# A decoder layer on one core: probabilities of four query blocks turned in pairs, against zero-padded copies of v

**Profile.** How to read it: one execution, slowest core, us unless ns; L and a number is a source line. 1 busy time by engine, 2 the same in 40 slices (tenths; PEclk the granted TensorE clock), 3 DMA queues, 4 the chain that set the end, 5 groups by cost and what they waited for, 6 DMA issues and landing times.

```text
span 576.7 us, 22355 instructions
## 1 busy us (share of the span) xinstructions
PE 524.5 (91%) x8180; PEld 449.3 (78%) x8180; DVE 444.2 (77%) x2842; ACT 413.6 (72%) x1004; POOL 349.8 (61%) x358
## 2 busy tenths in 40 slices
PE   4857678999999999999999999999999999999953
PEld 3545557888888888888888888888888888888841
DVE  2798979778889987998899878989899899413114
ACT  3888878766767678768867777778776778567541
POOL 2578556974647565656566654757465746486762
PEclk9878799999999999999999999999999999999985
DMA  7354432000100010000200010002001000000000
GB/s 212 133 167 128 162 116 58 21 3 1 40 19 5 3 35 8 21 3 3 76 20 4 2 59 3 3 3 75 4 3 40 1 21 3 3 1 19 2 18 18
DMA packets 21949, 21.85 MB, mean 38 GB/s; under 512 B 1872, under 2 KB 19792, under 8 KB 21840
## 3 DMA queue, kind: packets, MB, share of 16 engines
q1 hardware_dynamic: 21840, 20.42, 11.4%
HBM read 18.32 MB, written 2.10 MB: 35 GB/s over the span
## 4 chain that ended last, share of the span: by engine, by line
PE 75%; ACT 4%; issue 4%; POOL 3%; DVE 2%; POOLq 0%; ACTq 0%; DVEq 0%
PE ps_o L871 27%; PE ps_z L855 26%; PE ps_misc L750 6%; PE ps_pt L818 5%; PE ps_s L798 4%; PE ps_misc L828 3%; PE ps_misc L733 2%; PE ps_misc L758 2%; POOL h_lo L526 2%; ACT h_raw L674 1%; POOL acc L547 1%; ACT x L580 0%; PE ps_s L807 0%; POOL rstd L565 0%; DVE t L993 0%
## 5 line engine op out<-in xcount | busy, mean ns | idle before, releaser
L526 POOL TENSOR_TENSOR h_lo<-h_raw,h_hi 128x512 f16<-128x512 f32 x128 | 149.2, 1166 | 129.6 <-ACT h_raw L674 128.7
L871 PE MATMUL ps_o<-w_hi,h_lo 128*128 128x256 f16 x512 | 139.7, 273 | 3.4 <-POOL h_lo L526 3.4
L855 PE MATMUL ps_z<-x1t_hi,w_lo 128*128 128x256 f16 x512 | 139.9, 273 | 1.1 <-DVE x1t_lo L1019 1.1
L855 PE MATMUL ps_z<-x1t_lo,w_hi 128*128 128x256 f16 x512 | 139.6, 273 | 0.0
L871 PE MATMUL ps_o<-w_hi,h_hi 128*128 128x256 f16 x512 | 139.6, 273 | 0.0
L871 PE MATMUL ps_o<-w_lo,h_hi 128*128 128x256 f16 x512 | 139.6, 273 | 0.0
L855 PE MATMUL ps_z<-x1t_hi,w_hi 128*128 128x256 f16 x512 | 139.6, 273 | 0.0
L670 ACT ACTIVATE h_hi<-ps_z 128x512 f16<-128x512 f32 x128 | 75.6, 591 | 53.8 <-PE ps_z L855 53.8
L963 DVE MATCH_REPLACE8 taken<-next,taken 128x64 f32<-128x64 f32 (+4 forms) x480 | 110.7, 243 | 0.7 <-issue 0.7
L547 POOL TENSOR_TENSOR acc<-go_sb,acc 128x512 f32<-128x512 f32 x56 | 71.2, 1272 | 32.4 <-ACT go_sb L684 32.4
L958 DVE MAX8 next<-taken 128x8 f32<-128x64 f32 (+4 forms) x480 | 85.4, 245 | 0.0
(11 more groups left out here) (138 smaller groups left out, 991.2 us busy)
## 6 DMA issues: line engine op xcount, KB each, us to landing
w_raw<-in_w1t SPq DMA_DIRECT2D x8, 512.0 KB, 3.9
w_raw<-in_w2t SPq DMA_DIRECT2D x8, 512.0 KB, 5.0
xt_sb<-in_xt SPq DMA_DIRECT2D x8, 256.0 KB, 3.1
x_sb<-in_x SPq DMA_DIRECT2D x8, 256.0 KB, 3.5
xa_sb<-in_xt SPq DMA_DIRECT2D x7, 256.0 KB, 3.4
out<-out_sb SPq DMA_DIRECT2D x7, 256.0 KB, 2.5
ctx_sb<-in_ctx_w SPq DMA_DIRECT2D x8, 128.0 KB, 3.4
itok_sb<-in_itok SPq DMA_DIRECT2D x8, 128.0 KB, 2.9
```

Of the source, the lines that this page charges most:

```text
L526: nc.gpsimd.tensor_tensor(h_lo[:, e % 2, 2 * z:2 * z + 2, :], h_raw[:, z, :, :], h_hi[:, e % 2, 2 * z:2 * z + 2, :], ALU.subtract)\
L855: last = pe.matmul(ps_z[z][:, d * UT:(d + 1) * UT], w[:, e, c, at:at + P], x[:, c, :], start=n == 0, stop=n == len(terms) - 1)
L871: last = pe.matmul(ps_o[e % 2][:, b * D:(b + 1) * D], h[:, e % 2, c, b * SEQ:(b + 1) * SEQ], w[:, e, c, :], start=n == 0, stop=n == len(te ...
```

**Starting point.**

| | before |
|---|---|
| timed executions | 577.14, 581.07, 575.81 us; median 577.14 us |
| profiled execution | 578.48 us, span 576.7 us |
| granted TensorE clock, mean | 0.964 of full speed |
| TensorE matmul busy | 524.5 us, 91% of the span |
| VectorE | 444.2 us, 77% |
| ScalarE | 413.6 us, 72% |
| GpSimd | 349.8 us, 61% |
| chain that ended last | TensorE 75%, ScalarE 4%, issue 4%, GpSimd 3%, VectorE 2% |

**Computes.**

```python
# attention, 16 heads of 16, causal; of each row the 32 largest scores are kept
scores = einsum('bhqd,bhkd->bhqk', q, k) / 4;  scores[causal] = -inf
vals, idx = top_k(scores, 32);  attn = softmax(scores kept at idx, else -inf)
x = layernorm(x + (attn @ v) @ Wo.T + bo)
# experts: D 256, hidden 512, 8 experts
h = relu(einsum('edi,bsi->bsed', proj_in, x));  o = einsum('eid,bsed->bsei', proj_out, h)
gate = einsum('bks,bkse->bse', ctx_512, one_hot(itok, 8))
x = layernorm(x + einsum('bsei,bse->bsi', o, gate))
# ffn: Hadamard, 4-bit activations, ternary weights
xh = x @ H;  scale = max|xh| / 7;  xq = clip(round(xh / scale), -8, 7) * scale
x = layernorm(x + xq @ ternary(weight).T)
```

**Change tried.** The four shorter query blocks (0 to 3) lie in p_sb 64 columns each, so a transpose of 128 columns takes two of them: the even one comes to partitions 0 to 63, the odd one to 64 to 127. The first half of a tile thus has two transposes and an eviction of 128x256, where it had four and one of 64x512. The products with v take zero-padded copies of v for these blocks (v on the lower 64 partitions and zeros above, or the other way round), which two DMAs on SyncE's queue write for each unit once its v is evicted and the unit before has done its products. Rows of the result come in the block order 0, 2, 1, 3, 4, 6, 5, 7; the eviction of the turned attention output, now in four pieces, puts them right. pt_sb has 6 columns of blocks for 8 and isn't zeroed; v_pad is.

For the last unit the gated output of the last expert is added by VectorE straight from PSUM, one sequence at a time, where ScalarE scaled it and GpSimd added it; one of the two last ffn_residual steps goes from GpSimd to VectorE. The weights of an expert have a semaphore for each of the two matrices, and the first load doesn't wait for the second's buffer. All slot tables are new (left out below but for the new entry); the functions that read them are shown. ON_DVE, FINISH, PT_FROM, PT_COLS and TURNED are new constants.

```diff
@@ -83,6 +83,8 @@
 S_COLS = HI_FROM + pitch(1) * (HALF - 1) + keys(BLOCKS - 1)
 LO_FROM = 512 - HI_FROM
 ROUNDS = TOPK // 8
+PT_FROM, PT_COLS = (0, 2), (2, HALF)
+TURNED = (0, 2, 1, 3)
...
+FINISH = SLOTS + 1
...
 STEADY = {
...
+    "move_v": 0.75, "shift0": 0.75, "shift1": 0.25, "shift2": 0.5, "shift3": -1.25, "scores": -6.75,
...
+ON_DVE = ("ln3_apply", "ffn_residual")
...
             elif z == 1:
+                if v == SPLIT and e == EXPERTS - 1:
+                    for b in range(UB):
+                        put(base + at["experts"] + FINISH + b / 8, "dve", "gated_last", v, b)
+                    continue
...
-                put(base + at[name], "dve" if name == "ln3_apply" and v == SPLIT else engine, name, o)
+                put(base + at[name], "dve" if name in ON_DVE and v == SPLIT else engine, name, o)
...
+        v_pad = sb("v_pad", [P, 2, UB * HEADS, VW])
...
-        pt_sb = sb("pt_sb", [P, 2, HG, BLOCKS, QB])
+        pt_sb = sb("pt_sb", [P, 2, HG, sum(PT_COLS), QB])
...
-        w_loaded = [sem(f"w_loaded{i}") for i in range(STAGED)]
+        w1_loaded = [sem(f"w1_loaded{i}") for i in range(STAGED)]
+        w2_loaded = [sem(f"w2_loaded{i}") for i in range(STAGED)]
...
+                elif name == "move_v":
+                    sp.wait_ge(v_copied, v + 1)
+                    wait(sp, pv_ready, TILES * v)
+                    if v == 0:
+                        sp.wait_ge(pool_const, 1)
+                    sp.dma_start(v_pad[0:64, 0, :, :], v_sb[0:64, v % RING, :, :]).then_inc(s_pad, 16)
+                    sp.dma_start(v_pad[64:P, 1, :, :], v_sb[0:64, v % RING, :, :]).then_inc(s_pad, 16)
                 elif name == "load_w":
                     e, = args
                     wait(sp, w1_low_ready, e - STAGED + 1)
+                    sp.dma_start(w1_raw[:, e % STAGED, :, :], rows(w1t[e])).then_inc(w1_loaded[e % STAGED], 16)
                     wait(sp, w2_low_ready, e - STAGED + 1)
-                    sp.dma_start(w1_raw[:, e % STAGED, :, :], rows(w1t[e])).then_inc(w_loaded[e % STAGED], 16)
-                    sp.dma_start(w2_raw[:, e % STAGED, :, :], rows(w2t[e])).then_inc(w_loaded[e % STAGED], 16)
+                    sp.dma_start(w2_raw[:, e % STAGED, :, :], rows(w2t[e])).then_inc(w2_loaded[e % STAGED], 16)
...
-            nc.gpsimd.memset(pt_sb[:, :, :, :, :], 0.0).then_inc(pool_const, 1)
+            nc.gpsimd.memset(v_pad[:, :, :, :], 0.0).then_inc(pool_const, 1)
...
                 elif name == "copy_probs":
                     k, half = args
-                    rows = P if half else P // 2
+                    at, cols = PT_FROM[half], PT_COLS[half]
                     act.wait_ge(pt_ready, 2 * n + half + 1)
                     wait(act, pv_ready, n - 1)
                     act.activation(
-                        pt_sb[0:rows, k % 2, :, HALF * half:HALF * (half + 1), :].rearrange("p h j q -> p j h q"),
-                        ps_pt[0:rows, :].rearrange("p (j h q) -> p j h q", h=HG, q=QB), ACT.Copy)\
+                        pt_sb[:, k % 2, :, at:at + cols, :].rearrange("p h j q -> p j h q"),
+                        ps_pt[:, 0:cols * P].rearrange("p (j h q) -> p j h q", h=HG, q=QB), ACT.Copy)\
                         .then_inc(pt_copied, 1)
...
                     for c in range(CD):
-                        last = act.activation(ot_sb[:, c, :], ps_misc[:, c * UT:(c + 1) * UT], ACT.Identity,
-                                              bias=bv_sb[:, c:c + 1])
+                        for r in range(2):
+                            last = act.activation(
+                                ot_sb[:, c, :].rearrange("p (f i r q) -> p f i r q", r=2, i=2, q=QB)[:, :, :, r, :],
+                                ps_misc[:, c * UT:(c + 1) * UT]
+                                .rearrange("p (f r i q) -> p f r i q", r=2, i=2, q=QB)[:, :, r, :, :],
+                                ACT.Identity, bias=bv_sb[:, c:c + 1])
                     last.then_inc(ot_copied, 1)
...
-                    act.wait_ge(w_loaded[e % STAGED], 32 * (e // STAGED + 1))
+                    act.wait_ge(w1_loaded[e % STAGED], 16 * (e // STAGED + 1))
                     act.activation(w1_hi[:, e, :, :], w1_raw[:, e % STAGED, :, :], ACT.Square,
                                    accum_out=w_sq[:, e, 0:1])
+                    act.wait_ge(w2_loaded[e % STAGED], 16 * (e // STAGED + 1))
...
-                    for i in range(HALF):
-                        at = prob_at(HALF * half + i)
+                    for i in range(PT_COLS[half]):
+                        at = i * P if half == 0 else prob_at(HALF + TURNED[i])
                         last = pe.transpose(ps_pt[:, i * P:(i + 1) * P], p_sb[:, k % 2, at:at + P], ident[:, :])
...
+                    pe.wait_ge(s_pad, 32 * (v + 1))
                     for h in range(HG):
-                        for s, rows in enumerate(STRIPS):
+                        of = b * HEADS + g * HG + h
+                        values = v_sb[:, v % RING, of, :]
+                        for rows, head, at, right in ((STRIPS[0], h, 0, v_pad[:, 0, of, :]),
+                                                      (STRIPS[1], h, 0, v_pad[:, 1, of, :]),
+                                                      (STRIPS[2], h ^ SH, 2, values), (STRIPS[3], h ^ SH, 4, values)):
                             last = pe.matmul(ps_misc[rows, h * VW:(h + 1) * VW],
-                                             pt_sb[:, k % 2, h ^ SH * (s // 2), 2 * s:2 * s + 2, :]
-                                             .rearrange("p j q -> p (j q)"),
-                                             v_sb[:, v % RING, b * HEADS + g * HG + h, :], start=True, stop=True)
+                                             pt_sb[:, k % 2, head, at:at + 2, :].rearrange("p j q -> p (j q)"),
+                                             right, start=True, stop=True)
                     last.then_inc(pv_ready, 1)
...
+                elif name == "gated_last":
+                    b, = args
+                    dve.wait_ge(l2_done, RING_STEPS * (v + 1))
+                    dve.wait_ge(acc_done, EXPERTS * v + EXPERTS - 1)
+                    V.scalar_tensor_tensor(acc[:, b, :], ps_o[(EXPERTS - 1) % 2][:, b * D:(b + 1) * D],
+                                           gate[:, b, EXPERTS - 1:EXPERTS], acc[:, b, :], ALU.mult, ALU.add)\
+                        .then_inc(last_added, 1)
+                elif name == "ffn_residual":
+                    bs, _ = batches(name, v)
+                    dve.wait_ge(f_scaled, v + 1)
+                    V.tensor_tensor(t3[:, bs, :], f_sb[:, bs, :], x2[:, bs, :], ALU.add).then_inc(t3_ready, 1)
+                elif name == "ln2_stats" and v >= SPLIT:
+                    dve.wait_ge(last_added, v - SPLIT + 1)
+                    layernorm_stats(1, acc, v, batches(name, v)[0])
...
```

More of the change, by code:

```diff
@@ L113 @@
-    "x_plus_bo": 11.25, "gate_sums": 29.5, "turn_o": 36.5, "copy_ot": 35.5, "out_proj": 38.5, "ln1_stats": 39.25,
-    "rstd1": 39.25, "ln1_apply": 39.75, "turn_x1": 42.5, "x1t_high": 41, "x1t_low": 44.25, "gate_scale": 49,
-    "experts": 44, "relu": -0.5, "h_low": 1, "gate_out": -1, "gated_add": 1.5, "ln2_stats": 78, "rstd2": 78.25,
[3 rows of a table removed]
+    "move_v": 0.75, "shift0": 0.75, "shift1": 0.25, "shift2": 0.5, "shift3": -1.25, "scores": -6.75,
+    "copy_scores": -6.75, "exp": 4.75, "select": 2.75, "pace": 1.125, "keep": 7.5, "turn_probs": 9, "copy_probs": 7.5,
@@ new lines @@
+    "turn_probs2": 10.25, "copy_probs2": 10.25, "attend": 12.75, "normalise": 13.75, "load_xt": -15.25, "q": -11.75,
+    "copy_q": -12.5, "spread_q": -11.5, "k": 72.5, "copy_k": -2, "v": 128, "copy_v": 123.25, "load_x": -12,
+    "load_ctx": 30.25, "x_plus_bo": 19, "gate_sums": 29.25, "turn_o": 36.5, "copy_ot": 35.75, "out_proj": 38.75,
+    "ln1_stats": 39.5, "rstd1": 40.75, "ln1_apply": 39.5, "turn_x1": 42.5, "x1t_high": 40.5, "x1t_low": 44,
+    "gate_scale": 49.5, "experts": 44, "relu": -0.5, "h_low": 1, "gate_out": -0.5, "gated_add": 1.5,
@@ L119 @@
+    "ln2_stats": 77.75, "rstd2": 78.75, "ln2_apply": 80.5, "turn_x2": 80.5, "x2t_high": 79.5, "x2t_low": 82.25,
+    "hadamard": 83, "quantise": 84, "to_q4": 85.25, "turn_q4": 88.25, "copy_q4t": 86.75, "ffn": 89.5, "ffn_scale": 90,
+    "ffn_residual": 93, "ln3_stats": 99, "rstd3": 106.5, "ln3_apply": 109.25, "store": 110,
 }
 FIRST = STEADY | {
-    "shift0": 2, "shift3": -1, "scores": -5, "exp": 6, "select": 2, "pace": 1.75, "normalise": 12.75, "k": -40.25,
-    "v": -1.25, "copy_v": 0.25, "gate_sums": 25.25, "ln1_apply": 40.75, "x1t_low": 42.75, "h_low": -1.5,
@@ L123 @@
-    "copy_scores": -5.5, "x_plus_bo": 17, "relu": -1, "gated_add": -1, "load_x": 8.5, "shift2": -0.25,
-    "load_ctx": 25.25, "ln3_apply": 109.25, "shift1": -0.25, "turn_o": 38.5, "out_proj": 39.5, "gate_out": 0,
[5 rows of a table removed]
+    "shift0": 1.5, "shift1": -0.5, "shift2": -0.5, "shift3": -1, "scores": -5, "copy_scores": -4, "exp": 6.75,
```

(46 more changed lines are left out.)

**Effect.** About level: a run takes 0.38% less time than it did.

| | before | after |
|---|---|---|
| median of the timed executions | 577.3 us | 575.43 us |
| ratio, 95% interval | | 0.9962 (0.9948 to 0.9976) |
| profiled execution, span | 578.48 us, 576.7 us | 575.78 us, 574.0 us |
| first expert product starts | 88.85 us | 88.67 us |
| from there to the end of the last expert product | 468.52 us | 467.90 us |

The change is worth 0.4%, some 2 us, where 8.3 were forecast. The last three lines cut the span at two events that both kernels have, the first and the last product of the experts. I call the parts the start, the middle and the end. The end gained 1.9 us, the middle 0.6 and the start 0.2.

The account below looks back on a forecast made before the run. TensorE was taken to bound the kernel between about 90 and 545 us; 577.1 less 5.9 (transposes), 1.4 (end) and 1.0 (start) gave 568.8 us, 8 in 10 between 564.0 and 573.5, faster by over 1% at 0.72.

Parts of the forecast that it names:

- a piece of TensorE work that disappears is paid back nearly in full: Between about 90 and 545 us, where TensorE was taken as the bound, removed TensorE time shortens the kernel almost equally: 5.9 us.
- a gain of 1 us at the start: Up to 100 us, shorter evictions, split weight waits and new order may give or take 1 to 3 us; 1 gained.
- The 54 transposes in the middle: Two of eight fp32 transposes fewer per tile, 0.22 us a tile; some 27 tiles in the bound stage make 5.9 us.
- The products with v: In the attend step, the products stay 64 in number and of the same shape.
- SyncE's copies of v: Have about 15 us to land before the next unit's first attend; strongest way to slower: queue waits, 1.5 us per unit, 582 us.
- the last expert's shorter way: At the end, one VectorE operation, some 0.45 us, replaces ScalarE and GpSimd (0.48 and 1.27 us): 1.3 to 1.5 us less.
- ScalarE's terms: In the bound stage, smaller probability evictions save 6 us, attention-output copies in four pieces return about 2.5 us; off the path.

**Why the prediction was wrong.**

The forecast was 568.8 us (564.0 to 573.5) and faster by over 1%; the change gave 0.4%. The direction was right. By the traces the gain came to 2.7 us where the sum had 8.3: 0.6 for 5.9 in the middle, 1.9 for 1.4 at the end, 0.2 for 1.0 at the start.

**Main cause.** The pairs, one transpose for two query blocks, freed TensorE of 54 transposes, 5.9 us, in the stage between the first and the last expert product, and the stage got 0.6 us shorter. What took the rest is the new order of the steps (the new slot tables), which the forecast had at nothing there. With the new order alone, four transposes still in place, the stage was 4.75 us longer (473.27 us for 468.52). In that order the pairs then gave 5.65 us (467.62 us), nearly all of their 5.9, and 4.95 by the transposes alone. Taken the other way round, the whole change in the old order had a stage of 465.79 us, so there only 2.7 us of the 5.9 came through, and the new order then made it 2.1 us longer (467.90 us). Both ways end at the changed kernel. With the pairs alone in the old order all that follows the first unit was the same within 0.1 us (356.42 and 356.34 us for units 2 to 7), so the 2.7 us are the pairs' and not the end's or the loads'. How the loss divides between the order and waits depends on the way taken, as the two interact; that the order lengthens the stage is measured on both.

The stretches of the eight units, in us, each from a unit's first expert product to the next unit's (the last one to its last product):

| kernel | 1 | 2 | 3 | 4 | 5 | 6 | 7 | 8 |
|---|---|---|---|---|---|---|---|---|
| before | 61.99 | 62.42 | 60.06 | 62.09 | 61.29 | 59.93 | 52.65 | 48.08 |
| whole change in the old order | 61.36 | 61.70 | 60.22 | 61.45 | 60.64 | 59.72 | 52.60 | 48.08 |
| new order alone | 64.84 | 60.44 | 60.58 | 63.88 | 60.58 | 60.83 | 54.04 | 48.09 |
| whole change | 64.44 | 59.57 | 59.73 | 62.82 | 59.73 | 59.86 | 53.67 | 48.08 |

**The step that failed first: "a piece of TensorE work that disappears is paid back nearly in full".** It was read from a stretch of 100 us in which TensorE is busy for 99.4. In the order of before it fails: a unit has 8 transposes less, 0.87 us, and units 1, 2, 4 and 5 got 0.6 to 0.7 us shorter, units 3, 6 and 7 from 0.2 us shorter to 0.2 longer. In the new order it holds for most: from the new order alone to the whole change units 2 to 6 got 0.85 to 1.06 us shorter, units 1 and 7 0.4 us. The third unit's stretch shows both; windows view, the columns being TensorE, weight loads, VectorE, ScalarE, GpSimd. First the kernel before:

```profile
213.26:273.32 60.06, 59.42 (x1006) 51.92 (x1004) 52.84 (x351) 45.55 (x117) 37.10 (x39) 1.00 0.06 16
```

the change in the old order:

```profile
209.24:269.46 60.22, 58.77 (x998) 51.02 (x996) 53.53 (x352) 45.09 (x119) 36.62 (x39) 1.00 0.09 25
```

the new order alone:

```profile
213.12:273.70 60.58, 59.78 (x1006) 51.90 (x1004) 56.41 (x352) 45.89 (x117) 36.72 (x39) 1.00 0.07 20
```

the changed kernel with four transposes:

```profile
214.48:274.88 60.40, 59.79 (x1007) 51.89 (x1005) 56.22 (x352) 45.39 (x119) 36.79 (x39) 1.00 0.09 25
```

and the changed kernel itself:

```profile
212.68:272.41 59.73, 58.97 (x998) 51.06 (x996) 55.99 (x352) 45.30 (x119) 36.75 (x39) 1.00 0.09 25
```

In the old order this unit did not get shorter at all (60.06 to 60.22 us); TensorE's idle time grew from 0.64 to 1.45 us. In the new order it went from 60.58 to 59.73 us with the whole change, 0.85 us, and from 60.40 to 59.73, 0.67 us, by the transposes alone. VectorE is the next busiest engine: 53 to 56 of 60 us. Of the 7.2 us that it was idle in the first line, 5.0 us were three waits, as the waits view of VectorE in that stretch of before says (total, times, longest):

```profile
DVE amax L1070 <- PE ps_misc L750: 2.1, 1, 2.1
DVE t L993 <- PE ps_misc L750: 1.5, 1, 1.5
DVE x2t_lo L1019 <- ACT x2t_hi L662: 1.4, 1, 1.4
```

In the old order with the pairs these waits are still 2.1, 1.5 and 1.2 us, and TensorE has one new wait there, on VectorE's probabilities:

```profile
PE ps_pt L844 <- DVE p_sb L1004: 0.8, 1, 0.8
```

TensorE, with less to do, arrives earlier and waits for VectorE. Shown is that the freed time came back as waits and, in this unit, on whom. VectorE's busy time alone does not decide it: in the new order VectorE was busier (56.41 of 60.58 us), and there the transposes' time came through. Not shown is how much would come through with less work on VectorE: no run took any away.

**What also lengthened VectorE's chain.** In the quantisation the scale is a VectorE instruction on 2 elements per partition. In before:

```profile
L1073 DVE TENSOR_SCALAR xscale<-amax x9: 154/169/170, 167.1 to 567.0; 128x2 f32<-128x2 f32 x7, 128x1 f32<-128x1 f32 x2
```

and after (shortest, median, longest in ns):

```profile
L1111 DVE TENSOR_SCALAR xscale<-amax x9: 153/972/1094, 165.8 to 564.6; 128x2 f32<-128x2 f32 x7, 128x1 f32<-128x1 f32 x2
```

The timeline of before, of VectorE and of GpSimd:

```profile
287.85 0.17 DVE L1073 TENSOR_SCALAR xscale<-amax 128x2 f32<-128x2 f32 x1
...
287.88 1.16 POOL L526 TENSOR_TENSOR h_lo<-h_raw,h_hi 128x512 f16<-128x512 f32 x1 [0.64 <-ACT h_raw L674]
```

and of after:

```profile
286.86 0.98 DVE L1111 TENSOR_SCALAR xscale<-amax 128x2 f32<-128x2 f32 x1
...
286.66 1.15 POOL L541 TENSOR_TENSOR h_lo<-h_raw,h_hi 128x512 f16<-128x512 f32 x1
```

The instruction that starts 0.03 us ahead of GpSimd's takes 0.17 us; the one that starts 0.20 us behind it ends with it, 0.98 us later. The Trainium skill, page "SBUF — State Buffer", section "SBUF: two separate sides", says that a pair of SBUF ports is an exclusive lock between GpSimd and a VectorE instruction that is in a 2-port perf mode or, against a GpSimd instruction that reads SBUF, has two SBUF inputs; whoever starts first holds it for the whole instruction. Both traces agree, with 0.17 and 0.98 us for the same instruction; that the scale runs in such a mode is not shown here. VectorE's rounding of the Hadamard product, which frees the shared PSUM bank, stands behind it, and TensorE's query projections wait on them in the changed kernel (waits view of the stage: total, times, longest), which they didn't before:

```profile
PE ps_pt L838 <- DVE p_sb L998: 1.4, 4, 0.6
PE ps_misc L753 <- DVE rounded L1117: 1.1, 4, 0.3
```

That the holding is what makes those waits is inferred; no run took it away. Nor does it mark the units that lost time. With the whole change in the old order four of the nine scales took 1.03 to 1.10 us as well:

```profile
L1117 DVE TENSOR_SCALAR xscale<-amax x9: 153/171/1101, 163.6 to 560.0; 128x2 f32<-128x2 f32 x7, 128x1 f32<-128x1 f32 x2
```

They lie in units 2, 4, 5 and 6, of which three got 0.6 to 0.7 us shorter; in unit 3, which got no shorter, the scale took 0.17 us.

**The step that failed second: the order was booked as a gain of 1 us at the start, and as nothing in the middle.** The new slot tables alone made the kernel of before slower by 0.9% (582.8 us for 577.0), with 4.75 us more in the stage. With the pairs in place the stage lost 2.1 us to them: the first unit's stretch got 3.1 us longer (61.36 to 64.44 us), units 2 to 7 together 1.0 us shorter (356.34 to 355.39). A value projection moved from the second unit's stretch to the first's, which leaves the stage's work as it is. A part is plain work: one unit's key projection had stood ahead of the first expert product and now stands behind it, 24 matmuls in the stage for 16. First before, then after:

```profile
L733 PE MATMUL ps_misc<-xa_sb,wk_sb x16: 379/379/382, 144.1 to 335.2; 128*128 128x256 f32 x16
```

```profile
L753 PE MATMUL ps_misc<-xa_sb,wk_sb x24: 379/379/382, 113.0 to 306.0; 128*128 128x256 f32 x24
```

By the intervals between starts they hold TensorE for 3.55 us before and 5.19 us after: 1.6 us that the tables of slots would have shown. Four transposes went the other way, ahead of the first expert product, 0.4 us. The 0.9 us of the 2.1 that are left lie in waits that no run separates. The start gave nothing back for the projection in these traces (88.85 to 88.67 us); TensorE is busy there for only 28 to 29 of the 40 us from 60 on.

**Which parts held.** The 54 transposes in the middle are worth 5.8 us by the same intervals (24.8 us for 220 before, 19.1 for 166 with the whole change in the old order), close to the 5.9 forecast. The products with v kept their time: 19.3 us in both of these, and 20.1 and 20.2 us in the new order without and with the pairs. SyncE's copies of v landed in 2.7 us (4.2 at most), and no wait was put down to them. At the end 1.4 us were forecast from the last expert's shorter way: with the new end alone it was 1.1 us (19.3 to 18.2), and 1.9 us in the changed kernel. This term, too, hangs on the order: with the new order and the pairs but the old end, the end took 20.4 us, so that in the new order the new end was worth 2.9 us. ScalarE's terms held as well: its evictions of the probabilities went from 37.9 to 31.6 us busy, 6.3 us less for the 6 forecast, and those of the attention output from 6.7 to 9.1 us, 2.4 more for the 2.5 forecast:

```profile
L653 ACT ACTIVATE ot_sb<-ps_misc,bv_sb 128x256 f32<-128x256 f32 x16 | 6.7, 479 | 5.4 <-PE ps_misc L758 5.4
```

```profile
L669 ACT ACTIVATE ot_sb<-ps_misc,bv_sb 128x128 f32<-128x128 f32 x32 | 9.1, 379 | 3.7 <-PE ps_misc L778 3.7
```

(The costliest groups of ScalarE, before and after.) So the terms for single engines were right. What failed was the step from an engine's time to the kernel's, and the order's price in the middle, which had been left at nothing.

**What to carry to other kernels.**

Work removed from an engine that is busy for 99% of a stage need not shorten the stage: here 2.7 us of 5.9 came through in one order and 5.65 in another. Look at which step stands next on that engine and what it waits for, before booking the gain. A hand-placed order across engines is tuned to the durations it was made for, so its price and the gain from less work are not separate terms; here the order cost 4.75 us with four transposes and 2.1 us with two. To see such terms cut the traces at events that all kernels have, as a stage repeated to 0.1 us where whole executions differed by 4 us, and compare the granted clock of the two cuts first: at 0.80 for 11 us it made one stage 2.2 us longer.

**What the hardware showed that I had not expected.**

- A VectorE instruction on 2 elements per partition took 0.17 us when it started 0.03 us ahead of a GpSimd instruction on 128x512, and 0.97 to 1.09 us when it started 0.1 to 0.2 us behind one, ending with it. VectorE's busy time rose from 444.2 to 457.4 us; 1.8 of these 13.2 us are the steps moved to it, and nearly all the rest is a lengthening of the scale, the gate, the clipping and the gate sums (4.6, 3.6, 2.1 and 1.3 us). For the first two the trace has a GpSimd instruction running beside each long one.
- A ScalarE eviction of 128x128 took 0.379 us where one of 128x256 took 0.479: half the size, four fifths of the time.
- With the new order alone as the base (0.9% over the kernel before), one slot's shift of the query projections made it 5.5% over, and another place for the early loads and projections 4.4%: some 26 and 20 us.
